# Linear-attention stage: transfers moved to the sync engine, expert weights loaded one per step, turned x with a semaphore of its own

**Trace summary.** One profiled execution on the slowest core, in us unless ns is written; L12 is line 12 of the kernel. 1 busy time (PEld: TensorE's weight loads), 2 busy tenths in 40 slices (PEclk: granted clock), 3 DMA queues, 4 the chain that ended last, 5 costly groups with the idle time before them and its releaser, 6 DMA issues. The chain is left out here.

```text
span 1009.8 us, 23025 instructions
## 1 busy us (share of the span) xinstructions
PE 867.0 (86%) x7603; PEld 651.7 (65%) x7604; DVE 594.8 (59%) x1498; ACT 381.5 (38%) x1108; POOL 308.0 (31%) x463
## 2 busy tenths in 40 slices
PE   3888886699999584999999499999984799999985
PEld 1444443588888474999999377777862456666663
DVE  2688887456666453343433168778762467777762
ACT  1343443144444210212122024343431367776752
POOL 2455544433110151000000252323103354544321
PEclk9899998599999856999999789999996799999996
DMA  6796121797211011111102410000000000000000
GB/s 202 263 384 241 63 69 53 246 343 275 66 43 38 1 53 53 38 36 36 36 34 70 133 36 12 17 12 10 1 2 16 9 9 9 19 19 18 14 14 31
DMA packets 48426, 76.38 MB, mean 76 GB/s; under 512 B 5796, under 2 KB 34628, under 8 KB 48232
## 3 DMA queue, kind: packets, MB, share of 16 engines
q1 hardware_dynamic: 33224, 41.64, 12.5%
q0 software_dynamic: 6992, 23.99, 6.8%
q10 hardware_dynamic: 8144, 9.89, 2.9%
HBM read 43.11 MB, written 32.39 MB: 75 GB/s over the span
## 5 line engine op out<-in xcount | busy, mean ns | idle before, releaser
L785 ACT ACTIVATE a_prob<-a_p_s 128x512 f32<-128x512 f32 x128 | 70.3, 612 | 53.8 <-PE a_p_s L1052 53.8
L1419 PEld LDWEIGHTS e_p_h<-e_xs_t,e_w_now 128*128 128x128 f32 x736 | 88.0, 196 | 2.0 <-issue 0.9
L856 DVE TENSOR_REDUCE a_smax<-a_p_s 128x4 f32<-128x512 f32 x128 | 79.5, 683 | 16.1 <-PE a_p_s L977 15.8
L1419 PE MATMUL e_p_h<-e_xs_t,e_w_now 128*128 128x128 f32 x736 | 88.2, 279 | 0.5 <-issue 0.5
L1405 PE MATMUL e_p_y<-w,e_hidden_t 128*128 x368 | 83.2, 379 | 0.0
L1405 PEld LDWEIGHTS e_p_y<-w,e_hidden_t 128*128 128x128 f32 x368 | 68.1, 190 | 8.6
L1357 DVE TENSOR_SCALAR e_hidden_t<-e_p_h,e_b_now 128x128 f32<-128x128 f32 x92 | 25.9, 343 | 75.2 <-PE e_p_h L1419 75.2
L1341 ACT ACTIVATE e_hidden_t<-e_p_h,e_b_now 128x128 f32<-128x128 f32 x92 | 26.3, 368 | 112.3 <-PE e_p_h L1419 112.3
L559 PE MATMUL l_p_q<-l_wq,l_xn_t 128*128 128x512 f32 x128 | 66.1, 643 | 0.0
L1323 POOL DMA_DIRECT2D experts_output<-e_y x23 | 12.5, 544 | 168.6 <-DVE e_y L1375 168.6
L171 POOL TENSOR_SCALAR a_rstd<-a_mv 128x1 f32<-128x1 f32 x32 | 6.1, 190 | 168.3 <-DVE a_mv L879 168.2
(11 more groups left out here) (279 smaller groups left out, 2086.7 us busy)
## 6 DMA issues: line engine op xcount, KB each, us to landing
w<-in_w_w SPq DMA_DIRECT2D x16, 1024.0 KB, 13.6
tokens_by_expert<-a_zero POOLq DMA_DIRECT2D x16, 1024.0 KB, 9.7
context_values<-l_values ACTq DMA_DIRECT2D x16, 256.0 KB, 2.2
a_v<-context_values SPq DMA_DIRECT2D x16, 256.0 KB, 2.7
e_xs<-tokens_by_expert SPq DMA_DIRECT2D x23, 128.0 KB, 2.0
experts_output<-e_y POOLq DMA_DIRECT2D x23, 128.0 KB, 2.0
x<-in_x_seq SPq DMA_DIRECT2D x4, 512.0 KB, 5.8
context_turned<-l_ctx_t ACTq DMA_DIRECT2D x16, 128.0 KB, 1.9
```

The source lines that it names most:

```text
L785: nc.scalar.activation(prob[:, i, :], p_s[i][:], ACT.Exp).then_inc(exp_ready, 1)
L856: nc.vector.tensor_reduce(smax[:, i, 0:4], halves(p_s[i][:]), AX.X, ALU.max).then_inc(max_ready, 1)
L1419: t = nc.tensor.matmul(o, w1_now[:, s, i, j * P:(j + 1) * P], xs_t[:, i, :], start=i == 0, stop=i == KD - 1)
```

**Old kernel.**

| What | Value |
|---|---|
| time, median of 3 runs | 1005.37 us (1003.69 to 1006.86) |
| the profiled execution: its time, its span | 1011.5 us, 1009.8 us |
| ScalarE's copy of values (L440), 16 times | starts from 23.4 to 164.9 us |
| TensorE, VectorE, ScalarE busy in the whole span | 86%, 59%, 38% |
| 16 loads of expert weights | 1024 KB each, 13.6 us from issue to landing (median) |
| first transfer of the next stage issued | 182.21 us |

**Computes.**

```python
x = x + linear_attention(layernorm(x))          # T=128, B=16, 16 query heads of 64
    q  = x @ Wq.T + bq
    kk = layer_norm(x @ Wk.T + bk); v = layer_norm(x @ Wv.T + bv)
    s  = cumsum(outer(kk, v), axis=0) * rsqrt(t + 1)
    return einsum(mean_over_heads(softmax(q)), s)
x = x + cross_attention(layernorm(x), ctx)      # k = ctx @ Wk + bk, v = ctx @ Wv + bv
x = x + mixture_of_experts(layernorm(x))        # 8 experts, w1 (1024x256) and w2 (256x1024) each
```

**Patch.** The sync engine now issues, in an unrolled loop over 20 steps, the stores of turned context and values, one expert weight load, the next context tile and the store of the new x; ScalarE issues none of these any more. The copy of turned x raises `xt_copied` itself; the two context copies behind it raise the new `ctx_copied`, for which TensorE waits ahead of the value product. The waits at the end of the stage for the stores (`kept`) move from ScalarE to the sync engine.

```diff
@@ sync
-            for e in range(E):
-                sp.dma_start(k.w1[:, e], w["w1"][e].rearrange("(c p) n -> p c n", p=P)).then_inc(k.loaded["ffn"], 16)
-                sp.dma_start(k.w2[:, e], w["w2"][e].rearrange("(c p) n -> p c n", p=P)).then_inc(k.loaded["ffn"], 16)
+
+            def expert_weights(i):
+                t, name = ((k.w1, "w1"), (k.w2, "w2"))[i % 2]
+                sp.dma_start(t[:, i // 2], w[name][i // 2].rearrange("(c p) n -> p c n", p=P)).then_inc(
+                    k.loaded["ffn"], 16)
...
-            with sp.Fori(0, N) as n:
-                hold(sp, x1_ready, n + 1)
-                sp.dma_start(k.x1_dram[bass.ds(n * P, P), :], row(k.x, n)).then_inc(stored, 16)
+            for step in range(N + 4):
+                if 2 <= step < N + 2:
+                    n, slot = step - 2, step % 2
+                    sp.wait_ge(values_copied, n + 1)
+                    sp.dma_start(k.ctx_t_dram[n], ctx_t[:, slot]).then_inc(kept[slot], 16)
+                    sp.dma_start(k.values_dram[n], values[:, slot]).then_inc(kept[slot], 16)
+                    expert_weights(n)
+                if 1 <= step < N - 1:
+                    n, slot = step - 1, (step - 1) % 2
+                    sp.wait_ge(xt_ready, n + 1)
+                    sp.dma_start(token[:, slot, :], k.ctx_tok[n + 2]).then_inc(token_loaded[slot], 16)
+                if step >= 4:
+                    n = step - 4
+                    sp.wait_ge(x1_ready, n + 1)
+                    sp.dma_start(k.x1_dram[n * P:(n + 1) * P, :], row(k.x, n)).then_inc(stored, 16)
...
@@ scalar
-                    nc.scalar.copy(xn_t[:, s, :], p_xt[:, 0:D])
+                    nc.scalar.copy(xn_t[:, s, :], p_xt[:, 0:D]).then_inc(xt_copied, 1)
                     after(act, kept[s], 32 * st.use(1))
                     nc.scalar.copy(ctx_t[:, s, 0, :], p_xt[:, D:D + P])
-                    nc.scalar.copy(ctx_t[0:C - P, s, 1, :], p_xt[0:C - P, D + P:2 * D]).then_inc(xt_copied, 1)
-                    if not isinstance(st.pair, int) or n + 2 <= N:
-                        act.dma_start(token[:, s, :], k.ctx_tok[bass.ds(n + 2, 1)].rearrange("a s c -> (a s) c")
-                                      ).then_inc(token_loaded[s], 16)
+                    nc.scalar.copy(ctx_t[0:C - P, s, 1, :], p_xt[0:C - P, D + P:2 * D]).then_inc(ctx_copied, 1)
...
                         values_copied, 1)
-                    act.wait_ge(values_copied, n + 1)
-                    act.nop(nofuse=True)
-                    act.dma_start(k.ctx_t_dram[bass.ds(n, 1)].rearrange("a p c d -> (a p) c d"), ctx_t[:, s]).then_inc(
-                        kept[s], 16)
-                    act.dma_start(k.values_dram[bass.ds(n, 1)].rearrange("a p h c -> (a p) h c"), values[:, s]
-                                  ).then_inc(kept[s], 16)
@@ tensor
                     if st.starts(1):
                         pe.wait_ge(xv_loaded, 32)
+                    pe.wait_ge(ctx_copied, n + 1)
                     for i, rows in enumerate((P, C - P)):
```

More of the change, by code:

```diff
@@ L298, in linear_attention @@
         token, ctx_t, values = sb("token", [P, 2, C]), sb("ctx_t", [P, 2, KD, P]), sb("values", [P, 2, H, 32])
+        ctx_copied = sem("ctx_copied")
         xv_loaded, token_loaded = sem("xv_loaded"), [sem("token0"), sem("token1")]
@@ L337, in _ @@
             sp.dma_start(k.b1[:], k.b1_in.rearrange("p (e j) -> p e j", e=E)).then_inc(k.loaded["ffn"], 16)
-            for e in range(E):
-                sp.dma_start(k.w1[:, e], w["w1"][e].rearrange("(c p) n -> p c n", p=P)).then_inc(k.loaded["ffn"], 16)
-                sp.dma_start(k.w2[:, e], w["w2"][e].rearrange("(c p) n -> p c n", p=P)).then_inc(k.loaded["ffn"], 16)
+            def expert_weights(i):
+                t, name = ((k.w1, "w1"), (k.w2, "w2"))[i % 2]
+                sp.dma_start(t[:, i // 2], w[name][i // 2].rearrange("(c p) n -> p c n", p=P)).then_inc(
+                    k.loaded["ffn"], 16)
             sp.dma_start(k.wg[:], w["gate"].rearrange("(c p) n -> p c n", p=P)).then_inc(k.loaded["wg"], 16)
-            with sp.Fori(0, N) as n:
-                hold(sp, x1_ready, n + 1)
-                sp.dma_start(k.x1_dram[bass.ds(n * P, P), :], row(k.x, n)).then_inc(stored, 16)
+            for step in range(N + 4):
[13 more added lines that the diff above has]
+                    sp.dma_start(k.x1_dram[n * P:(n + 1) * P, :], row(k.x, n)).then_inc(stored, 16)
+            sp.wait_ge(kept[0], 32 * (N // 2))
+            sp.wait_ge(kept[1], 32 * (N // 2))
             sp.wait_ge(stored, 16 * N)
@@ L441, in work @@
                         values_copied, 1)
-                    act.wait_ge(values_copied, n + 1)
-                    act.nop(nofuse=True)
-                    act.dma_start(k.ctx_t_dram[bass.ds(n, 1)].rearrange("a p c d -> (a p) c d"), ctx_t[:, s]).then_inc(
-                        kept[s], 16)
-                    act.dma_start(k.values_dram[bass.ds(n, 1)].rearrange("a p h c -> (a p) h c"), values[:, s]
-                                  ).then_inc(kept[s], 16)
             pipeline(act, N, 4, work)
-            act.wait_ge(token_loaded[0], 16 * (N // 2 + 1))
-            act.wait_ge(kept[0], 32 * (N // 2))
-            act.wait_ge(kept[1], 32 * (N // 2))
         @block.vector
```

**Outcome.** New time over old: 0.9927, so faster.

The changed kernel takes 1000.39 us (median of 12 runs, 998.72 to 1002.93); the kernel before, run beside it, 1007.92 us (12 runs, 1003.69 to 1012.61). The ratio is 0.9927, with a 95% interval of 0.9907 to 0.9947: 7.5 us faster. The profiled execution took 999.42 us, its span 997.7 us against 1009.8 us. The first transfer of the next stage is issued at 172.76 us instead of 182.21 us, so 9.5 us of the 12.1 us between the two spans lie in the linear stage. The other 2.6 us lie in later stages, whose code is the same, and one execution of each does not show why; the execution profiled before was one of the longer ones (1011.5 us, 3.6 us over the median).

A forecast was written before the change was run, and what follows sets the result against it. TensorE's loop was taken to set the linear stage's pace; 0.6 to 0.7 us a step over 14 full steps gives 9 to 10 us, part of it lost to VectorE: 996.5 us predicted, range 991 to 1001.5.

The forecast's parts named there:

- The issue of the stores held the copy of x: Linear stage, ScalarE: without its own issue of the values store, the copy of turned x starts some 0.3 us earlier.
- The query product need not wait for the context copies: Linear stage, TensorE: with turned x released on its own, the query product starts 0.32 us earlier after the copy.
- VectorE, with less time free, would take part of the gain back: Linear stage: VectorE's free 1.4 us a step shrink by as much as the gain, so its late steps will show.
- Loading the expert weights one per step neither costs nor gains: Linear stage: expert loads, wanted only in a later stage, go from one burst to one per step, without effect.
- The sync engine gets late to its loop, but the first tokens (tiles of context) that it loads are wanted two steps on, so that costs nothing: Start of the linear stage: the sync engine's late arrival is harmless, its first tokens being wanted two steps later.
- The rival, that tokens land too late behind a 1 MB load in the same queue and stretch every step: Linear stage: tokens land 18.2 us after issue, step about 9.3 to 9.7 us, kernel 1011 us; chance of slower 0.04.

**Why the prediction was right, and which step of it failed.**

The main cause of the gain is what was forecast: two waits left the loop of TensorE that sets the pace, the wait for ScalarE's copy of turned x, which stood behind ScalarE's own issue of the stores, and the wait of the query product for the two context copies behind that copy. Each full step went from 9.14 to 8.43 us, 0.71 us less where 0.6 to 0.7 had been read from one step of the trace, one of the shorter kind; in every second step of the loop over pairs the copy of x had started 0.73 us behind the last transpose, not 0.36. Over the 15 steps from the first copy of values to the last that is 10.6 us. With a semaphore of its own for turned x alone the step was 0.31 us shorter, with the moved transfers alone 0.39 us, with both 0.71 us, so the two parts add up and neither hides the other.

**The issue of the stores held the copy of x: right.** The copy started 0.36 us behind the last transpose before and 0.04 us after. The store itself did not become faster: the values landed 2.4 us after their issue, 2.2 us before. The Trainium skill, DMA: Bandwidth & Descriptors, section "Issuing engines are not separate DMA queues", says that issuing from several engines saves only the time of the sequencer, usually small beside the transfer; the trace agrees (0.34 us beside 2.2 us), and here that small time stood in the loop that sets the step.

**The query product need not wait for the context copies: right.** It started 0.38 us behind the end of the copy of x before and 0.05 us after.

**VectorE, with less time free, would take part of the gain back: did not happen.** Its wait for TensorE shrank from 22.3 to 13.3 us over 16 steps and did not vanish; from the fourth step on the changed kernel's steps lie between 8.39 and 8.49 us.

**Loading the expert weights one per step neither costs nor gains: right for the step.** Alone it left the step at 9.15 us and the time within the measurement (ratio 0.9983, 0.9957 to 1.001).

**The sync engine gets late to its loop, but the first tokens (tiles of context) that it loads are wanted two steps on, so that costs nothing: wrong, the step that failed.** The third tile's context is wanted in the third step's transposes, which stand at the beginning of that step, 0.5 us behind the copy of values that ends the second. The sync engine was held behind the expert biases until about 30 us, and six more loads stood in its program before that one, which it issued at 33.58 us. TensorE stood still for 3.9 us, its granted clock fell in that time (to 0.50 from 34 to 36 us), and the third step took 14.19 us instead of 8.4: 5.8 us lost. With this load and the next put back on ScalarE's queue the kernel took 995.53 us, 4.9 us less. Its third step still took 10.14 us, because the first tile's stores, which the same late engine issued at 33.32 and 33.84 us, held up the context copies.

**Not foreseen: three stretches at the lower clock went away.** Two traces of the kernel before show a granted clock of about 0.53 over half a query product in the same three steps, the second, the third and the fourteenth, and each is some 1.7 us longer for it; within these steps the changed kernel has such a stretch only behind its stall. That fits what the kernel with the semaphore for turned x alone did: by its steps it should gain 15 x 0.31 = 4.7 us, and it took 998.95 us, 9.0 us less; in its trace no step runs at the lower clock. The Trainium skill, TensorE: Matmul & The Clock Gate, section "HAM oscillation — how this bites in real kernels", tells of loops whose waits let the clock fall so that the next work starts slow; the trace agrees with that at the 3.9 us stall, and in the kernel before the falls stand behind stretches in which TensorE was idle for 0.9 to 1.6 us.

So by the steps of the trace: 10.6 us from shorter steps, about 5.1 us from the clock, 5.8 us lost in the third step, 9.9 us in sum, where the trace shows 9.7 us from the first copy of values to the last; the whole kernel gained 7.5 us, with an interval of 5.3 to 9.4 us. The shorter steps were foreseen; that the forecast of 9 us less came out at the right size is also luck, because two terms that it lacked, 5.1 us gained and 5.8 us lost, nearly cancel.

**The rival, that tokens land too late behind a 1 MB load in the same queue and stretch every step: did not happen.** Issued one per step, an expert load landed in 5.7 us instead of 13.6 us and a token in 5.5 us, in time from the fourth step on.

**Still open:** why the clock falls in just these three steps. Kernels in which both waits stand show seven such steps in 45 (two traces of the kernel before, and one with only the expert loads spread); five kernels with at least one wait removed show none within these steps except in a third step with a stall. But spreading the loads alone, which removes no wait, left one fall, in the tenth step. And before the change TensorE waited 0.94 us ahead of the slow query product of the second step and 1.55 us ahead of that of the fourteenth, while the eighth, tenth and twelfth, with the same wait of 1.55 to 1.57 us, ran at full clock. So the length of this wait is not shown to be the cause. How often the falls occur in an execution of median length is open too, as both traces of the kernel before are of longer ones (1011.5 and 1013.01 us).

**What to carry to other kernels.**

A transfer issued by an engine that also computes costs that engine's time at that place in its program: read from the timeline whether a copy that others wait for starts right behind an issue. Release a result by the instruction that makes it, and let only its own reader wait for the rest. Before moving transfers to an engine with room, look at what that engine waits for at the start of the stage: here the sync engine, held until 30 us by what came first in its program, handed that delay to the context load and the stores that had been put behind it.

**What the runs showed of the hardware.**

The granted clock of TensorE was 0.53 to 0.54, near the lower of its two levels (0.50, 1.2 GHz), over stretches of 3.5 to 3.6 us at the same three steps in two executions of the same kernel; in the first of them these stand behind stretches of 1.5 to 3.2 us in which TensorE was busy for 0.56 to 1.68 us. In the kernel before, the issue of a transfer by ScalarE took 0.34 to 0.36 us in quiet steps and up to 1.11 us while the burst of expert loads was queued; on the sync engine a single issue of a 1 MB load took between 0.43 and 7.28 us in that burst, and 0.45 us in a full step of the changed kernel.
